# Four row gathers in sequence, weights held until the first has landed, blocks of tiles 2 and 3 placed by ScalarE

**Profile.** The page is one execution under the profiler, slowest core; times in us unless marked ns, Lnnn a source line. Parts: engine busy times, 40 slices in busy tenths (PEclk is TensorE's granted clock), DMA queues, the critical chain, the costliest instruction groups (busy, mean ns, idle before and its releaser), DMA issues.

```text
span 92.1 us, 1613 instructions
## 1 busy us (share of the span) xinstructions
PE 71.7 (78%) x479; PEld 45.1 (49%) x486; DVE 70.7 (77%) x144; ACT 63.5 (69%) x113; POOL 64.1 (70%) x76
## 2 busy tenths in 40 slices
PE   3940795623997378999999999999999886977560
PEld 3920354311785155565664656646566554633120
DVE  3600259999639978799999989989989998698830
ACT  4320358697487879989898898898988987731100
POOL 3677057162548799999999999999999966258200
PEclk9999999999669999999999999999999999999999
DMA  0999974470002030434607526113022020220353
GB/s 8 223 337 406 314 234 109 78 236 0 7 0 80 34 103 11 114 118 117 221 23 219 144 87 227 62 53 121 0 114 81 33 114 4 109 114 7 119 223 121
DMA packets 7225, 10.88 MB, mean 118 GB/s; under 512 B 2544, under 2 KB 2608, under 8 KB 7216
## 3 DMA queue, kind: packets, MB, share of 16 engines
q1 hardware_dynamic: 6864, 10.43, 35.1%
q0 software_dynamic: 208, 0.33, 1.3%
q10 hardware_dynamic: 144, 0.01, 0.1%
HBM read 6.31 MB, written 4.46 MB: 117 GB/s over the span
## 4 chain that ended last, share of the span: by engine, by line
POOL 31%; issue 27%; PE 11%; ACT 10%; DVE 9%; DMA 9%; POOLq 1%; DVEq 0%
POOL xs L204 13%; POOL qm L227 7%; DMA rows<-mix_w,row 7%; POOL clipped L211 7%; POOL xm L220 5%; PE y_ps L579 5%; PE gu_ps L601 3%; ACT q L276 2%; DMA tokens<-token 2%; ACT y_bf L269 2%; PE y_ps L638 2%; ACT q_t L283 2%; PE qt_ps L585 1%; DVE w_t L451 1%; ACT w_t L300 1%
## 5 line engine op out<-in xcount | busy, mean ns | idle before, releaser
L204 POOL TENSOR_TENSOR xs<-y_bf,inv_in 128x1024 f32<-128x1024 bf16 x15 | 32.1, 2143 | 6.5 <-ACT y_bf L269 6.2
L579 PE MATMUL y_ps<-x_sb,mix_all 128*128 128x512 f32 x32 | 19.0, 677 | 12.1 <-ACT mix_all L335 7.3
L276 ACT ACTIVATE q<-xs,rscale 128x512 f32<-128x512 f32 x32 | 21.3, 712 | 1.3 <-DVE rscale L418 1.0
L283 ACT ACTIVATE q_t<-qt_ps 128x1024 bf16<-128x1024 f16 x16 | 16.4, 1024 | 6.3 <-PE qt_ps L585 6.2
L400 DVE TENSOR_REDUCE y_ps<-xs 128x2 f32<-128x1024 f32 x15 | 18.3, 1220 | 0.0
L638 PE MATMUL o_ps<-w_t,qm_t 128*128 128x512 bf16 x72 | 17.7, 379 | 0.8 <-ACT qm_t L295 0.5
L601 PE MATMUL gu_ps<-raw,q_t 128*128 128x256 bf16 x128 | 17.6, 280 | 0.0
L601 PEld LDWEIGHTS gu_ps<-raw,q_t 128*128 128x128 bf16 x128 | 12.3, 97 | 9.3 <-issue 7.4
L579 PEld LDWEIGHTS y_ps<-x_sb,mix_all 128*128 128x128 f32 x32 | 5.2, 206 | 13.6 <-issue 13.0
L424 DVE TENSOR_TENSOR gu<-gu_ps,s_in 128x512 f32<-128x512 f32 x16 | 10.9, 683 | 1.2 <-PE gu_ps L601 1.2
L220 POOL TENSOR_TENSOR xm<-clipped,inv_mid 128x256 f32<-128x256 bf16 x16 | 10.8, 675 | 1.4
(11 more groups left out here) (58 smaller groups left out, 71.6 us busy)
## 6 DMA issues: line engine op xcount, KB each, us to landing
x_sb<-x SPq DMA_DIRECT2D x16, 256.0 KB, 2.9
out<-res SPq DMA_DIRECT2D x16, 256.0 KB, 2.0
raw<-w_gate SPq DMA_DIRECT2D x1, 512.0 KB, 4.9
raw<-w_up SPq DMA_DIRECT2D x1, 512.0 KB, 6.2
raw<-w_down SPq DMA_DIRECT2D x1, 512.0 KB, 8.8
picked_dram<-picked SPq DMA_DIRECT2D x1, 256.0 KB, 2.9
mix_all<-picked_dram SPq DMA_DIRECT2D x4, 48.0 KB, 2.1
rows<-mix_w,row POOLq DMA_INDIRECT x4, 6.1
```

Of the source, the lines that this page charges most:

```text
L204: nc.gpsimd.tensor_tensor(xs[t % N][:, :, :], y_bf[t % N][:, :].unsqueeze(1).to_broadcast([P, 2, T]), inv_in[:, :, :], ALU.mult).then_inc( ...
L276: nc.scalar.activation(q[t % N][:, m, :], xs[t % N][:, m, :], ACT.Copy, bias=ROUND_TO_F16, scale=rscale[:, t, m:m + 1]).then_inc(q_done, 1)
L283: nc.scalar.activation(q_t[t % N][:, :, :, :], qt_ps[t % 2][:, :, :, :], ACT.Copy, bias=-float(OFFSET)).then_inc(qt_out, 1)
L579: nc.tensor.matmul(y_ps[t % 2][:, :], mix_all[:, t, :], x_sb[:, t * T:(t + 1) * T], start=True, stop=True).then_inc(y_done, 1)
```

**Old kernel.**

| | us |
|---|---|
| median of 3 runs | 94.34 (94.31 to 94.59) |
| the profiled execution | 93.95 |
| its span, from the first to the last instruction | 92.1 |
| busy in the span: PE / DVE / ACT / POOL | 71.7 / 70.7 / 63.5 / 64.1 |
| mean granted TensorE clock | 0.980 of full |

**Reference program.**

```python
y     = einsum('bct,bcd->bdt', x, weights[token])      # 64 x 32 x 512
xf    = y.reshape(-1, 512).astype(bf16)
qg,sg = quant(xf * inv_gate);  qu,su = quant(xf * inv_up)
gate  = (qg @ w_gate.T) * sg * s_wgate                 # 512 -> 256
up    = (qu @ w_up.T)   * su * s_wup
inter = clip(silu(gate) * up, -10, 10).astype(bf16)
qi,si = quant(inter * inv_inter)
out   = x + (qi @ w_down.T) * si * s_wdown             # 256 -> 512
```

**Patch.** Three things are changed. SP waits until the gather of tile 0 has landed before it issues `w_gate`, and so everything behind it. POOL issues the four `gather_rows` in sequence, and the gather of `picked` after them. The blocks of tiles 2 and 3 are no longer copied per tile by DVE and ACT: ACT copies each of the four diagonal blocks for both tiles in one instruction (`place_pair`), ahead of `quantise(0)`. PE also runs 14 more products without a reader ahead of the first mixing product.

```diff
@@ SP
             load(0)
             load(1)
+            sp.wait_ge(rows_in[0], 16)
             load_weights(0, w_gate)
             load(2)
             load_weights(1, w_up)
@@ POOL
             pool.wait_ge(row_done, 1)
-            gather_rows(0)
-            gather_rows(1)
+            for t in range(EARLY):
+                gather_rows(t)
             pool.indirect_dma_start(picked[:, :], None, mix_w.rearrange("s c d -> s (c d)"),
...
-            for t in range(2, EARLY):
-                gather_rows(t)
@@ ACT
+            def place_pair():
+
+                for t in range(2, EARLY):
+                    act.wait_ge(rows_in[t], 16)
+                for j in range(PER):
+                    nc.scalar.activation(mix_all[j * C:(j + 1) * C, 2:EARLY, j * C:(j + 1) * C],
+                                         rows[j * C:(j + 1) * C, 2:EARLY, :], ACT.Copy).then_inc(placed_pair, 1)
+
...
                 if i == 1:
                     spread_to_sbuf(3, inv_mid[:, :], inv_mid_ps[:, 0:I])
+                    place_pair()
...
                 if i in (1, 2):
-                    place_lower(i + 1)
                     for c in range(IC):
                         part_of_down(i - 1, c)
@@ DVE
-                if i in (1, 2):
-                    place_upper(i + 1)
                 if i in (1, 2, 3):
                     for c in range(IC):
                         fold(i - 1, c)
@@ PE
-                if t < EARLY:
+                if t < 2:
                     pe.wait_ge(placed_upper, PER // 2 * (t + 1))
                     pe.wait_ge(placed_lower, PER // 2 * (t + 1))
+                elif t == 2:
+                    pe.wait_ge(placed_pair, PER)
                 elif t == EARLY:
                     pe.wait_ge(blocks_in, 16 * PER)
...
             spread(2 * TC, 2 * IC, s_in_ps)
+            keep_warm(WARM_UP, y_ps[1])
             pe.wait_ge(spread_evicted, 2)
```

More of the change, by code:

```diff
@@ L119, in adaln_ffn @@
         channel_done, in_row_done, row_done = sem("channel_done"), sem("in_row_done"), sem("row_done")
-        placed_upper, placed_lower = sem("placed_upper"), sem("placed_lower")
+        placed_upper, placed_lower, placed_pair = sem("placed_upper"), sem("placed_lower"), sem("placed_pair")
         spread_done, spread_evicted = sem("spread_done"), sem("spread_evicted")
```

**Outcome.** New time over old: 0.966, so faster.

The changed kernel took 91.29 us as the median of four runs (91.18 to 91.84), against 94.47 for the kernel before beside it: ratio 0.966, interval 0.958 to 0.973, so 3.2 us less where 5.4 were forecast. Medians here are of all runs; the ratios and their intervals leave out runs that lie more than 1.5% above the fastest of their kernel. The profiled execution has a span of 89.4 against 92.1.

A forecast was written before the change was run, and what follows sets the result against it. POOL's steady state, from its smoothing of tile 4, was taken as the bound: its start moves from 28.95 to 23.5, 5.4 us less. Profiled 93.95 becomes 88.5; plus 0.39, 88.9 against 94.34; range 87.8 to 91.8.

The forecast's parts named there:

- the moment to watch: The start of POOL's smoothing of tile 4, 28.95 us before the change, forecast at 23.5.
- the prediction's signs of being wrong: Gather landing past 8, ACT waiting in `place_pair`, tile 4's product waiting past 22, low clock around 17 to 21, or end unmoved.
- The hold: Gather of tile 0, freed from competing weight loads, lands at 5.9 us instead of 9.07.
- The rival of a part: Gather of tile 0 waits for one transfer's turn; hold saves 1.3 us, landing 7.8, time 90.8; chance 0.16.
- that of nothing: The 6.16 us are the gather's own; landing stays 9.07, copies' removal alone gives 92.0; chance 0.07.
- The weights: Behind the hold, `w_down` lands 7.8 us after it ends, at 13.7, 0.9 later than before.
- The copies off DVE: Without 1.99 us of copies, DVE is ready for `w_down` at 12.6 at the latest and waits until 13.7.
- the pair on ACT: Copies take 1.0 us from 11.6, ending before ACT's first part of `w_down` at 14.4; cost nothing, at the late end 1.0.
- From there to S: From ACT's first part of `w_down`, 11.44 us less 2.43 of copies and waits: 9.0, reaching 23.5.
- S: Start of POOL's smoothing of tile 4, taken as the start of its steady state: 28.95 us before, 23.5 forecast.
- `picked` moved back: Its gather lands at 15.1, tile 4's blocks at 21.6; this path allows S from 23.3, barely hidden behind 23.5.
- the rival of the slow clock: PE slow between tile 0's gate products and tile 1's transposes; 1.52 us not saved, time 90.4; chance 0.17.

The follow-up runs named there:

- the placing alone: The kernel before with only ACT's `place_pair` for tiles 2 and 3, no hold, old gather order, no new products: 90.84 us, ratio 0.963.
- the filled kernel with five gathers: The changed kernel with tile 4 fetched by a fifth row gather and 48 products ahead of tile 2: 89.90 us, ratio 0.953.
- five gathers as such: The changed kernel with tile 4 fetched by a fifth row gather: 90.52 us, ratio 0.950.
- `picked` third: The changed kernel with the gather of `picked` back in third place: 91.76 us, ratio 0.958.
- The two kernels with filled waits: The changed kernel with more reader-less products in TensorE's waits: with the hold 88.98 us, ratio 0.935; without it 89.52 us, 0.933.
- the kernel with filled waits: The changed kernel, hold kept, with 48 instead of 8 products ahead of tile 2 and 40 instead of 16 ahead of tile 4: 88.98 us, ratio 0.935.

**Why the prediction was right, and where it was not.**

The forecast named the moment to watch, and the steps up to 20 us held. The measured 91.29 lies near the high end of its range, 91.8. That end was set for other causes (a gather only partly freed, a slow clock between the gate products of tile 0 and the transposes of tile 1), so that the late blocks of tile 4 stayed inside it is in part luck. One of the prediction's signs of being wrong was seen in full: the product of tile 4 waited for blocks past 22.

- *The hold*: landing 5.9 forecast, 5.56 measured. The rival of a part (7.8) and that of nothing (9.07) fall for the gather. The prediction called that first rival the rule of a whole packet at a time; its 1.3 us are the price of a whole transfer, so the landing refutes this price, and no run here tries the rule itself. The fixed cost of about 2.0 us in the Trainium skill (DMA: Bandwidth & Descriptors, section "Anatomy of one DMA — SWDGE (gpsimd) path") compares with 2.5 us from the start of the issue to landing, of which 1.18 is the issue; the trace is 0.5 above it.
- *The weights*: `w_down` at 13.7 forecast, 13.98 measured, and DVE stood there for 2.49 us. This is why the hold gains so little: 3.5 us at the gather against a new wait for `w_down`. Even so ACT's first part is 1.2 to 2.3 us earlier than in the traces without the hold (15.96 to 17.04), and then the blocks of tile 4 take most of that.
- *The copies off DVE* and *the pair on ACT*: 1.09 for the pair against 1.0, begun at 12.23 against 11.6; ACT's first part of `w_down` at 14.71 against 14.4. The pair cost nothing, as forecast, but with no slack left: `quantise(0)` behind it ended at 14.67, DVE's step at 14.68.
- *From there to S*: the eviction of tile 3 came 5.3 us after that part, where it had been 6.0, and the waits of 0.44 and 1.52 are gone. The 9.0 from ACT's part to S are borne out where POOL does not wait for tile 4: 8.63 in the placing alone, without the hold, and in the filled kernel with five gathers; 9.6 to 9.8 without the new products, with five gathers as such and with `picked` third, where the clock was low in that time.
- *`picked` moved back* is **the step that failed**: "It hides behind 23.5, barely". The mechanism was named, its size was off. The blocks were in at 23.6, not 21.6: `picked` landed 0.2 later than forecast, SP issued the four reads in 3.07 us instead of 1.88, and the last landed 2.7 after its issue instead of 2.1. Then the product took 2.04 instead of 1.10, the rival of the slow clock at another place than I had it. 0.2 + 1.2 + 0.6 + 0.9 = 2.9 of the 3.1 us between this path's 23.3 and 26.43; the rest are small gaps. In other runs: with the clock up for tile 4's product S is 24.24, 24.59 and 24.72, and with the blocks out of the way 23.66.
- A flaw of method: S was taken for the start of the steady state. Already before, tiles 5 and 6 came 4.4 and 4.0 us after the tile before and the later ones 3.8. The kernel with five gathers shows that S can move by 0.9 and tile 6 not follow.

Left open: what part of the gain over the placing alone (0.963 against 0.952, with intervals that overlap) is the hold and what part the new order of the gathers; and what makes runs at full clock differ by 1.7 us. The two kernels with filled waits are the lowest in ratio, 0.935 with the hold and 0.933 without, against 0.952 for the changed one on that chip; part of that distance may be chance, since the first interval overlaps that of the changed kernel.

**What to carry to other kernels.**

Before holding a transfer back, list all that stands behind it on its queue and when each is needed: here the hold mostly moved the wait to the last weight, and holding more slowed a write behind it. In these traces a small copy on VectorE cost what GpSimd's running instruction had left; put it on ScalarE or into GpSimd's idle time. When several chains end within 1 us of each other, price the next two as carefully as the first, TensorE's clock after each wait included.

**What was not expected.**

SP's issue of a DMA stalled in some traces. In that of the changed kernel the third of four equal reads took 1.66 us instead of 0.47, and in that stretch the DMA queues show a fetch of instructions, which the same four issues in 1.88 us do not have beside them in the kernel with filled waits:

```profile
q1 hardware_dynamic: 782, 0.10, 32.8%
q8 instruction: 1, 0.02, 4.6%
```

```profile
q1 hardware_dynamic: 770, 0.10, 30.9%
```

In four of the traces the fetch (16 KB, 1.0 to 1.4 us) overlapped the four issues, and these took 2.44 to 3.07 us; in the ten others, that of the kernel before included, it lay elsewhere and they took 1.86 to 1.89. That the fetch is the cause is argued from this, not shown by moving it alone.
